# Order of two steps on VectorE in the expert tiles: copy of the transposed rows, and split of the activations

### What does this kernel compute?

```
# layer 0 (hidden width 1024)
h = xm @ W1.T + b1[i];  h = h * sigmoid(h)
out = out + mask * (h @ W2.T + b2[i])
# layer 1 (hidden width 512)
hid  = gelu(z @ W1[e] + b1[e])
outs = hid @ W2[e] + b2[e]
```

### What does the change do?

In each turn VectorE does the copy of the transposed rows of tile j+2 before the split of the activations of tile j+1, where it did it behind it. TensorE, ScalarE and SyncE keep their order, and no wait value, buffer or operation is changed.

```diff
                     with dve.Fori(0, (XT - 2) // 2) as r:
                         for par in range(2):
+                            turned(2 * r + par + 2, par)
                             tile(2 * r + par + 1, 1 - par)
-                            turned(2 * r + par + 2, par)
                             out(2 * r + par, par, 16 * r + 16)
                     for j in range((XT - 2) // 2 * 2, XT):
+                        if j + 2 < XT:
+                            turned(j + 2, j % 2)
                         if j + 1 < XT:
                             tile(j + 1, (j + 1) % 2)
-                        if j + 2 < XT:
-                            turned(j + 2, j % 2)
                         out(j, j % 2, 16 * (j // 2) + 16)
```

### What did one profiled run look like?

How to read it: one execution, slowest core, us unless ns; L and a number is a source line. 1 busy time by engine, 2 the same in 40 slices (tenths; PEclk the granted TensorE clock), 3 DMA queues, 4 the chain that set the end, 5 groups by cost and what they waited for, 6 DMA issues and landing times. The chain is left out here.

```text
span 2569.3 us, 50760 instructions
## 1 busy us (share of the span) xinstructions
PE 1899.8 (74%) x15004; PEld 1242.3 (48%) x15005; DVE 1557.6 (61%) x3203; ACT 1109.9 (43%) x2280; POOL 778.3 (30%) x954
## 2 busy tenths in 40 slices
PE   5996889844889999992098899999985330399940
PEld 2772334544779998991054223333325330277740
DVE  3654566474556666664486788878836873255556
ACT  2653555443644444440154267667673432133310
POOL 1444777224800000005456022222220327300036
PEclk8996999755679999996599699999997555699975
DMA  4335443023721111114334322222101016222244
GB/s 138 111 111 160 134 143 100 16 83 136 241 80 49 46 48 49 49 39 154 94 120 148 91 67 79 77 68 79 35 1 44 33 34 218 95 83 82 82 159 148
DMA packets 194992, 239.08 MB, mean 93 GB/s; under 512 B 25700, under 2 KB 154500, under 8 KB 194340
## 3 DMA queue, kind: packets, MB, share of 16 engines
q1 hardware_dynamic: 176836, 183.16, 22.8%
q0 software_dynamic: 17696, 54.02, 6.2%
q10 hardware_dynamic: 320, 0.16, 0.0%
HBM read 132.90 MB, written 103.84 MB: 92 GB/s over the span
## 5 line engine op out<-in xcount | busy, mean ns | idle before, releaser
L876 DVE TENSOR_REDUCE a_mx<-a_pmx 128x1 f32<-128x512 f32 (+2 forms) x960 | 495.1, 573 | 179.3 <-PE a_pmx L809 132.8
L964 ACT ACTIVATE a_probs<-a_pst 128x512 f32<-128x512 f32 (+3 forms) x928 | 421.2, 524 | 239.9 <-PE a_pst L824 239.0
L1986 POOL DMA_INDIRECT m_got<-m_ys_d,m_slot x128 | 128.0, 1000 | 768.8 <-issue 768.4
L1849 PE MATMUL m_ph<-m_zh,m_w 128*128 128x256 f16 x2808 | 321.3, 274 | 18.6 <-DVE m_zh L1927 18.4
L1863 PE MATMUL m_py<-m_w,m_zh 128*128 x2808 | 319.3, 273 | 0.2
L1849 PEld LDWEIGHTS m_ph<-m_zh,m_w 128*128 x2808 | 271.9, 98 | 59.7 <-issue 26.3
L1863 PEld LDWEIGHTS m_py<-m_w,m_zh 128*128 128x128 f16 x2808 | 268.4, 98 | 35.6 <-issue 2.1
L910 POOL TENSOR_SCALAR_AFFINE_SELECT a_probs<-a_probs 128x512 f32<-128x512 f32 x256 | 163.1, 637 | 313.7 <-ACT a_probs L964 312.6
L824 PE MATMUL a_pst<-a_Qs,a_Ks 50*128 50x192 f16 (+5 forms) x1344 | 211.9, 301 | 53.8 <-ACT a_probs L964 24.8
L836 PE MATMUL a_pacc<-a_probs,a_V 128*32 128x128 f32 (+5 forms) x2688 | 245.3, 438 | 5.9 <-POOL a_probs L912 3.7
L799 PE MATMUL a_pmx<-a_Ks,a_Qs 48*128 48x192 f16 (+4 forms) x1280 | 214.6, 315 | 34.1 <-DMA a_V<-v_d 33.5
(11 more groups left out here) (208 smaller groups left out, 2929.8 us busy)
## 6 DMA issues: line engine op xcount, KB each, us to landing
xs_d<-a_zero POOLq DMA_DIRECT2D x26, 768.0 KB, 4.3
m_zh<-xs_d SPq DMA_DIRECT2D x78, 256.0 KB, 2.7
m_ys_d<-x_res SPq DMA_DIRECT2D x78, 256.0 KB, 2.2
v_d<-p_vt SPq DMA_DIRECT2D x16, 1024.0 KB, 4.5
parts_d<-p_part SPq DMA_DIRECT2D x64, 256.0 KB, 2.6
a_V<-v_d SPq DMA_DIRECT2D x32, 512.0 KB, 3.9
a_Qs<-parts_d SPq DMA_DIRECT2D x192, 64.0 KB, 2.2
a_Ks<-parts_d SPq DMA_DIRECT2D x192, 64.0 KB, 2.2
```

The source lines that it names most:

```text
L876: nc.vector.tensor_reduce(mx[:, par % 2, part, hs[0]:hs[0] + len(hs), i], src, AX.X, ALU.max, negate=True).then_inc(m_done, 1)
L964: nc.scalar.activation(probs[:, (hg * NV + v) % NPB, h:h + per, q0:q1], src, ACT.Exp, scale=HD ** -0.5 / QK_SCALE ** 2).then_inc(exp_done, 1)
L1849: mm = nc.tensor.matmul(ph[:, (G * par + g) % 4, q * ROWS:(q + 1) * ROWS], self.w1[:, bass.ds(e, 1), c, wp, m * P:(m + 1) * P].rearrange(" ...
L1986: pool.indirect_dma_start(got[:, t % NG, k, :], None, self.ys_d[:, :], bass.IndirectOffsetOnAxis(ap=self.slot[:, k, t:t + 1], axis=0)).the ...
```

### What were the times without the change?

| what | value |
|---|---|
| time, median of 3 | 2575.09 us |
| span of the profiled execution | 2569.3 us (its own time is not recorded) |
| TensorE busy, whole span | 1899.8 us (74%) |
| VectorE busy, whole span | 1557.6 us (61%) |
| ScalarE busy, whole span | 1109.9 us (43%) |
| copy `pt` to `xT` (L1927, VectorE) | 78 times, 0.683 us each |
| split, cast (L1933) and subtraction (L1935), VectorE | 234 times, 425 and 693 ns |
| activation, layer 0 (L1897) and layer 1 (L1899), ScalarE | 561 and 473 ns |
| first and second product (L1849, L1863), TensorE | 321.3 and 319.3 us |
| expert tiles of layer 0, of layer 1 | about 742 to 1171 us, 2214 to 2470 us |

### What happened to the run time?

Faster: a run takes 1.1% less time than it did.

| | before | after |
|---|---|---|
| time, median of 4 runs each, same chip | 2575.54 us | 2546.57 us |
| lowest and highest run | 2571.13, 2583.0 | 2540.34, 2548.97 |
| ratio | | 0.9885 (95% interval 0.9857 to 0.9913) |
| span of the profiled execution | 2569.3 us | 2544.5 us (its own time 2546.33) |
| mean granted clock | 0.835 | 0.833 |

The kernel is 1.15% faster. The stage of layer 1 begins with the transposes at 2224.2 us, not at about 2214 as the table of the kernel before has it. Of the 24.8 us by which the two spans differ, 24.2 us lie in the expert tiles of layer 1. The expert tiles of layer 0 take the same time, though VectorE's order changed there too.

What follows compares the result with a forecast made beforehand. The prediction took TensorE to bound both expert stages. From 2575.1 us it subtracted 18.4 us of layer 1 waits, with no other term reaching the end, giving 2556.7; it predicted 2556.5 us, range 2551 to 2567.

Steps and rivals of the forecast that it cites:

- which wait: Layer 1 expert tiles: TensorE's first matmuls of a tile wait for VectorE's copy, 18.4 us in 19 waits.
- the copy would end 1.9 us before it is needed: Layer 1: with the copy first, it starts at about 2303.0 and ends at 2303.7, 1.9 us before its need.
- the term of 18.4 us: Layer 1: TensorE's 19 waits for the copy, at most 1.0 us each, would all go, saving 18.4 us.
- the hole of 1.03 us: Layer 1 timeline: TensorE ends its second product at 2305.59 and starts the next tile at 2306.62.
- layer 0 keeps its time: Layer 0: the later split ends at about 913.9, needed about 918.9; some 5 us of slack remain, no time lost.
- The strongest way to a slower kernel: Layer 0: ScalarE, held by the late split, frees ph banks late; 39 tiles lose 0.6 us each, 23 us, giving 2580.
- the split hangs on ScalarE: Layer 1: the split of tile j+1 stands before the copy on VectorE and hangs on ScalarE; copy starts only at 2305.70.

### Why was the prediction wrong in size and right in the rest?

**The main cause of the outcome.** In the expert tiles of layer 1 TensorE had to wait for VectorE's copy of the next rows, over 1 us in nearly every second tile and hardly at all in the others, because that copy stood behind a split which hung on ScalarE. With the copy first, the stage from the first transpose to the last matmul fell from 249.4 to 225.2 us, which is 24.2 of the 24.8 us between the two profiled spans. With the new order in layer 1 alone the stage took the same 225.2 us. With it in layer 0 alone the kernel stayed as it was (ratio 1.0003, 0.9988 to 1.0018).

**Right: the direction, which wait, and that it goes entirely.** A faster kernel had a chance of 0.9. The prediction said that the copy would end 1.9 us before it is needed. It now ends at 2273.66 us and is wanted at 2275.3, 1.6 us later. The waits of the weight loads in layer 1 went from 28.0 us to 0.9.

**Wrong: the term of 18.4 us, "the whole 18.4 us should go".** This is the step that failed, in its size. The forecast was 2556.5 us (2551 to 2567), measured were 2546.57. The term was read as the idle time drawn on the matmul track, as was the hole of 1.03 us (2305.59 to 2306.62). There the end of a matmul is drawn 273 ns after its start, while the next one starts 0.11 us behind it, so each hole is drawn about 0.17 us too short. By the starts of the matmuls the wait for the copy cost 22.4 us: 21.6 in the 19 tiles counted, and 0.8 in the 18 others, where the idle time was drawn as none. Another 2.9 us the prediction had put at nothing: in the old order each second product started 0.08 us later behind the transposes than in the new one, for a reason that is not shown. With 0.4 us elsewhere this makes 25.7 us. Two starts of a first product two tiles apart stood 12.80 us from each other before and 11.37 after. Less 1.5 us for a clock that rose later in the profiled run of the kernel after, that is the 24.2 measured. The waits of the weight loads, on record before the change, came near with 28.0 us. With 24.2 in place of 18.4 the forecast would have been 2550.9 us.

**The 4 us that are left** between 2550.9 and the measured 2546.57 us are not explained. In the two profiled runs the rest of the program took the same time within 0.6 us. The kernel before alone ran between 2563.9 and 2580.6 us in 15 further runs, with a median of 2571.5 there and not 2575.5. In eight profiles the tiles of layer 1 began anywhere from 2222.2 to 2230.4 us. Spread of this size is enough for 4 us, but nothing here shows that it is all of them.

**Right: layer 0 keeps its time.** The prediction had the split end 5.5 us behind the transposes (908.44 to 913.9); it ends 5.2 us behind (907.05 to 912.25), and the product that needs it starts 5.6 us after that, where some 5 us were forecast. The strongest way to a slower kernel was that ScalarE, held by the late split, would free the banks late and cost 0.6 us in each of 39 tiles. ScalarE's wait did appear, 123.6 us of it, but it did not reach TensorE: the stage kept its length (428.5 and 428.6 us).

**Half seen: why the copy came late.** The prediction said that the split hangs on ScalarE, and did not ask why it came so late in every second tile. It was a table load of 1.28 us in each turn of the loop. With ScalarE's loop written out and the old order kept, the table loads of layer 1 fell from 19 to 1 and the stage to 229.3 us, 20.1 us less. With both remedies it took 224.6 us, no better than the change alone beyond 0.6 us.

**The hole follows the copy's end.** With the copy put between the two halves of the split, in layer 1 alone, a hole of some 0.25 us in 19 tiles was left and the stage took 229.1 us. With the copy put last in each turn, behind VectorE's work on the second product, the weight loads' waits grew to 72 us and the kernel, in one run, to 2632.87 us.

### What carries over to other kernels?

On an engine that executes in order, put first the short step on which the engine that bounds the stage waits next, and behind it the long step that has a whole turn to spare; how late a step may be is read from the start of the instruction that consumes it. Price TensorE's holes by the starts of its matmuls, not by the idle time drawn between them; the waits of its weight loads are a quick second reading (here 28.0 us where the starts gave 25.7 and the drawn idle time 18.4). Before moving steps, ask what holds up the late one: here it was a table load repeated in every turn of a loop, and taking it away gave four fifths of the gain with the order left as it was.

### What did the runs show of the hardware?

- ScalarE loaded its activation table once in each turn of a loop with one function only (19 loads of 1.283 us in each layer); with the loop of layer 1 written out it loaded it once there. The activation followed 0.01 us behind the load's end, and the load put it back by 1.27 us (2.97 us after the first product's start, 1.70 without a load).
- With the copy put last (one run), TensorE's holes came with a lower clock. Its idle stretches were 2.0 and 1.3 us by turns. Its granted clock, 1.00 from 2250 to 2430 us before and after the change, was 0.91 in most windows of 20 us. In 12 tiles, each with a stretch of some 2.0 us ahead of it, 24 matmuls took 4.10 to 4.46 us in place of 2.79 (in others behind such a stretch they did not); over one such group the granted clock was 0.60, so they ran in large part at 1.2 GHz and not at 2.4. Of the 63 us by which that stage grew, about 19 are not in the holes.
- A matmul of 256 columns was drawn 273 ns long while the next started 0.11 us after it, so a hole behind a row of them was drawn 0.17 us too short (1.03 us for 1.20).
- The idle time that the change made on VectorE (112.6 us before the copy in layer 1, the wait for the first rows included) and on ScalarE (123.6 us before the activations in layer 0) did not lengthen either stage.
